# Exchanging the two column parts of layer two, and ranking both of them without adds of part three in between

### Which function is being tuned?

```python
h = relu(layernorm(x))
neigh = segment_sum(h[src], dst, 3125)                  # layer one: rows by src, added at dst
x = x + relu(relu(((1 + eps) * h + neigh) @ W1 + b1) @ W2 + b2)
h = relu(layernorm(x))
weights = einsum('rb,bio->rio', coefficients, bases)    # 16 relations
out = h @ w_self.T
for r in range(16):                                     # layer two: rows by dst and type, added at src
    msg += where(edge_type == r, h[dst] @ weights[r], 0)
x = x + out.at[src].add(msg)
```

### What does the change do?

The part EARLY of layer two takes columns 160 to 399 and LATE columns 0 to 159; the widths stay. RANK_GROUPS goes from 6 to 0, so that ranking LATE follows ranking EARLY directly and the groups of part three all run beside EARLY's sort.

```diff
-SORTS = [..., (1, 0, 240, 4, 5, 6), (1, 240, 160, 4, 5, 6)]
+SORTS = [..., (1, 160, 240, 4, 5, 6), (1, 0, 160, 4, 5, 6)]
...
-RANK_GROUPS = 6
+RANK_GROUPS = 0
 BESIDE = [(0, 0), (0, 19), (0, 31), (RANK_GROUPS, 47), (0, 24)]
```

More of the change, by code:

```diff
@@ L24 @@
 EP = N_EDGES // EC
-SORTS = [(0, 0, 72, 4, 4, 13), (0, 72, 128, 4, 4, 11), (0, 200, 200, 2, 4, 26), (1, 0, 240, 4, 5, 6), (1, 240, 160, 4, 5, 6)]
+SORTS = [(0, 0, 72, 4, 4, 13), (0, 72, 128, 4, 4, 11), (0, 200, 200, 2, 4, 26), (1, 160, 240, 4, 5, 6), (1, 0, 160, 4, 5, 6)]
 EARLY, LATE = 3, 4
```

### What does the profiler show before the change?

One profiled execution on the slowest core, in us unless ns is written; L12 is line 12 of the kernel. 1 busy time (PEld: TensorE's weight loads), 2 busy tenths in 40 slices (PEclk: granted clock), 3 DMA queues, 4 the chain that ended last, 5 costly groups with the idle time before them and its releaser, 6 DMA issues.

```text
span 1203.2 us, 15327 instructions
## 1 busy us (share of the span) xinstructions
PE 952.2 (79%) x3911; PEld 523.7 (44%) x3911; DVE 799.7 (66%) x2360; ACT 469.9 (39%) x1383; POOL 819.3 (68%) x815
## 2 busy tenths in 40 slices
PE   4777657987760759976679998999999998769686
PEld 2443324543330647755544444555544443223233
DVE  7895558965569989994643443888866665445343
ACT  7443312654310018883414333777732211112122
POOL 0177767777767777777742457777777777777773
PEclk9688877999885879996879999999999999999999
DMA  4443432443332434544318886111112112121112
GB/s 102 125 136 107 137 93 76 144 132 112 110 97 79 123 101 145 179 129 128 111 46 256 261 274 198 49 47 47 47 49 52 51 52 51 52 53 51 53 51 76
DMA packets 53238, 125.84 MB, mean 105 GB/s; under 512 B 15984, under 2 KB 26881, under 8 KB 52777
## 3 DMA queue, kind: packets, MB, share of 16 engines
q0 software_dynamic: 32512, 66.55, 20.8%
q1 hardware_dynamic: 19873, 55.94, 14.5%
q10 hardware_dynamic: 770, 2.37, 0.6%
HBM read 70.59 MB, written 54.20 MB: 104 GB/s over the span
## 4 chain that ended last, share of the span: by engine, by line
POOL 24%; PE 19%; DVE 14%; issue 8%; DMA 2%; ACT 2%; SPq 0%; ACTq 0%; POOLq 0%; DVEq 0%
POOL gathered L546 21%; PE ps L1303 8%; PE ps L1411 5%; POOL gathered L520 4%; DVE scratch L975 3%; DVE node_hot L1054 3%; PE ps L1250 2%; DVE spare L873 2%; DMA gathered<-h_table,row_of 1%; PE ps L1272 1%; PE ps L1274 1%; DVE gathered L970 1%; PE ps L1308 1%; DVE gathered L965 1%; DMA z_table<-spare 1%
## 5 line engine op out<-in xcount | busy, mean ns | idle before, releaser
L520 POOL DMA_INDIRECT gathered<-h_table,row_of x416 | 424.4, 1020 | 191.1 <-issue 120.1
L546 POOL DMA_INDIRECT gathered<-z_table,row_of x392 | 393.2, 1003 | 174.0 <-issue 116.7
L1303 PE MATMUL ps<-node_hot,spare 128*128 128x506 f32 x864 | 385.1, 600 | 45.0 <-ACT spare L698 41.6
L1054 DVE TENSOR_SCALAR node_hot<-iota_f,key_of 128x506 f32<-128x506 f32 x432 | 223.7, 531 | 164.8 <-PE ps L1303 158.0
L1308 PE MATMUL ps<-node_hot,gathered 128*128 128x506 bf16 (+1 forms) x1248 | 247.0, 356 | 103.5 <-DMA gathered<-h_table,row_of 76.0
L1303 PEld LDWEIGHTS ps<-node_hot,spare 128*128 128x128 f32 x864 | 162.1, 192 | 251.2 <-issue 251.2
L1308 PEld LDWEIGHTS ps<-node_hot,gathered 128*128 128x128 bf16 x1248 | 127.7, 106 | 206.8 <-issue 142.7
L698 ACT COPY spare<-gathered 128x128 f32 x432 | 98.1, 295 | 260.6 <-SPq L494 196.8
L612 ACT ACTIVATE scratch<-scratch,code_b 125x208 f16<-125x208 f16 (+1 forms) x328 | 114.3, 430 | 175.3 <-DVE scratch L991 175.3
L621 ACT ACTIVATE gathered<-gathered,code_b 125x128 f16<-125x128 f16 x240 | 103.8, 517 | 153.6 <-DVE gathered L965 153.6
L1054 DVE TENSOR_SCALAR node_hot<-iota_h,key_of 128x506 bf16<-128x506 f16 (+1 forms) x416 | 107.3, 330 | 22.7 <-PE ps L1308 22.4
(11 more groups left out here) (227 smaller groups left out, 710.4 us busy)
## 6 DMA issues: line engine op xcount, KB each, us to landing
z_table<-spare SPq DMA_DIRECT2D x50, 448.0 KB
z_table<-zeros_z SPq DMA_DIRECT2D x23, 896.0 KB
gathered<-h_table,row_of POOLq DMA_INDIRECT x416, 2.9
gathered<-z_table,row_of POOLq DMA_INDIRECT x392, 2.6
z_table<-spare SPq DMA_DIRECT2D x50, 52.0 KB
z_table<-zeros_z SPq DMA_DIRECT2D x23, 104.0 KB
h_table<-gathered SPq DMA_DIRECT2D x1, 1092.0 KB
w_table<-spare SPq DMA_DIRECT2D x2, 512.0 KB, 7.6
```

The lines of the kernel that those rows point to most:

```text
L520: pool.indirect_dma_start(place.rearrange("p j d -> p (j d)"), None, h_table, bass.IndirectOffsetOnAxis(ap=row_of[s][:, k:k + 1], axis=0)) ...
L546: pool.indirect_dma_start(whole_rows[0:n, k % RING_SLOTS, :], None, z_table, bass.IndirectOffsetOnAxis(ap=row_of[s][0:n, c:c + 1], axis=0) ...
L1054: V.tensor_scalar(node_hot_of[s][:, n % HOTS[s], :], (iota_f if s >= EARLY else iota_h)[:, 0:WIDE[s]], key_of[s][:, k:k + 1], None, ALU.is ...
L1303: last = T.matmul(psf[:, bass.ds(offs[i], WIDE[s])], stage[:, n % STAGES, :], node_hot_of[s][:, n % HOTS[s], :], start=False, stop=False, ...
```

### How fast was the old version?

| what | value |
|---|---|
| median of three runs | 1209.87 us |
| profiled execution, its own time | 1205.0 us |
| span in the trace of that execution | 1203.2 us |
| GpSimd busy | 819.3 us (68% of the span), 815 instructions |
| layer one's gathers (L520) | 416, mean 1020 ns; 120.1 us of "issue" between them |
| layer two's gathers (L546) | 392, mean 1003 ns; 116.7 us of "issue" between them |
| L546, longer waits, all at L533 (store milestones) | 55.8 us in 4 |
| L520, waits for adds (PE L1308) | 5.8 us in 19, none over 0.3 us |
| layer two's adds (PE L1303) | 864 matmuls, 385.1 us; 45.0 us idle before them, 41.6 of it for staged rows (ACT L698) |
| DMA engines busy, 640 to 735 us | 0.81 to 0.94 in stretches of 15 to 20 us |

### What was expected?

The prediction took GpSimd's gathers to bound both layers and summed 1209.87 + 26 (layer one's stall) - 28 (layer two's waits removed) to about 1208 us, range 1193 to 1222 us.

### Faster or slower?

About level: a run takes 0.4% less time than it did.

The changed kernel took 1205.81 us (median of 20 runs, 1197.0 to 1209.9) against 1210.18 us before (20 runs beside them). The ratio is 0.996, 95% interval 0.9941 to 0.998: 2.4 to 7.1 us faster (1210.18 times one minus the ends). The profiled execution took 1203.07 us and its span is 1201.2 us (before: 1203.2 us).

The account below looks back on a forecast made before the run.

Parts of the forecast that it names:

- +26 and -28: Whole kernel: layer one ends about 26 us later, TensorE in layer two gets back 28 us of its 41.6 us idle.
- GpSimd's gathers bound both layers: Both layers: GpSimd issues a gather about every 1.25 us, waits for almost nothing else, so any stall moves the end.
- the ring fills and GpSimd stands about 26 us: Layer one, part three: with no adds until both ranks are done, GpSimd stands from about 416 to 442.6 us.
- 52 gathers of room in the ring: Layer one's ring holds 13 groups, 52 gathers; part three's 53rd, at 416.63 us, needs its first group added.
- The 4.83 us of one-hots: VectorE drops this work between the ranks and restarts at about 438.6 us instead of 443.42 us.
- released just in time: Layer one before the change: the first group of part three was added just in time for the gather at 416.63 us.
- the 4 us from VectorE's return to the next gather: Layer one: the gather needing the first group after VectorE's restart at 443.42 us went out at 447.54 us.
- the waits of 10.55 and 20.16 us go: Start of layer two: with the columns exchanged, GpSimd runs through from its first gather without these waits at store milestones.
- over 21 chunks of tiles 0 and 1, over 69 of tiles 0 to 5: Layer two, columns 240 to 399: must hold this many, from totals of 31 and 94 with all tiles alike.
- TensorE can follow: Layer two: TensorE, idle 41.6 us for staged rows, can follow GpSimd's earlier gathers; 28 us counted.
- The way to slower: Start of layer two: extra gathers on DMA engines 0.81 to 0.94 busy delay TensorE's adds; a third of gain lost, 1218 us.

### Why was the prediction right?

The main cause of the small gain: two effects of about 25 us on the same limiting engine, GpSimd, almost cancel. Ranking both parts of layer two without adds of layer one between them costs 24.5 us when done alone (1234.68 against 1210.19 us), the exchange of layer two's column parts saves 27.1 us when done alone (1183.14 us), and the whole change took 1205.81 us against 1210.18 us. The forecast was 1208 us, from +26 and -28.

*GpSimd's gathers bound both layers.* Borne out. Before the change GpSimd issued a gather about every 1.25 us, and of its waits within the two runs of gathers only three were over 5 us: 7.0 us for layer one's second part, and 10.55 and 20.16 us for the table. Each change to its waits came out in the time nearly one for one: in the runs of one half alone, a stall of 26.07 us cost 24.5 us, and waits of 30.7 us taken away gave 27.1 us. The Trainium skill, page "Perfetto Trace Analysis", section "What 'DMA-bound' means", lists this as one way to be DMA-bound: the issuing engine's track is solid with DMA slices, and a slice is the making of descriptors, not the moving of data. The trace fits it: in layer two a gather's slice lasts 946 ns at the median, the engine's next one follows after 0.30 us, its data land 2.6 us after issue, and between 820 and 1180 us the DMA engines are only about 0.2 busy; what GpSimd does within a slice no run shows.

*Without the six groups of adds, the ring fills and GpSimd stands about 26 us.* The stall was borne out, two readings behind it were not exact. The prediction counted 52 gathers of room in the ring; the whole change stalled for 24.62 us at the 53rd gather of layer one's third part, the ranks alone for 26.07 us. That the ring's room sets it was shown by giving the ring two more groups, with all else as in the change: the stall fell to 15.11 us and the time to 1195.01 us. The 4.83 us of one-hots that VectorE no longer does ahead of the second rank only shorten the stall: VectorE came back to the one-hots 87.9 us after part three's first gather, before the change 92.9 us.

The prediction took the 53rd gather to have been released just in time before the change, since the profile names an add beside its pause of 0.30 us. It was not: by the same trace the adds that it needs (twelve matmuls, three for each of four chunks) ran from 409.75 to 411.96 us, 4.7 us before the gather started at 416.63 us. The stall came all the same, as the change moves these adds behind 442.53 us, far more than 4.7 us. And the 4 us from VectorE's return to the next gather were read off a gather that had gone out with the usual pause, which gives only an upper bound: they were 2.3 us in the whole change (442.53 to 444.79 us) and 3.5 us with the ranks alone (437.89 to 441.37 us).

*The exchange gives the part of layer two that is gathered first (EARLY) the tiles that are stored first, so that the waits of 10.55 and 20.16 us go.* Borne out, and it could be read from the trace before: where the second and the third milestone were first waited for bounded how few early tiles the first 240 columns held, and the rest had to lie in the columns behind them. How many lie there was an estimate that takes all tiles to be equally common (over 21 chunks of tiles 0 and 1, over 69 of tiles 0 to 5). Counted in the reference's inputs with its default seed, columns 160 to 399 hold 27.5 and 71.6 chunks' worth of such edges, columns 0 to 239 only 5.3 and 22.7. After the change no gather of layer two but the first waited over 0.3 us. With the exchange kept and only those two waits put back (10.78 and 19.20 us), the kernel took 1212.07 us, ratio 1.0014 (0.9988 to 1.004).

*TensorE can follow.* Borne out: its idle time for staged rows in layer two fell from 41.6 to 14.5 us, 27.1 us that it had to give. More waits taken from GpSimd here would, by an estimate, soon meet TensorE: from 820 to 1180 us it is now busy 346.6 of 360 us, before the change 318.9 us. No run tried it.

*The way to slower, extra gathers stretching the table's stores.* It did not come: the table's matmuls took 105.3 us from first to last against 104.9 us.

The terms were off by 1 to 2 us each (26 for 24.5, 28 for 27.1), less than the intervals of the two runs (20.1 to 30.4 us slower, 23.4 to 33.4 us faster). In the two profiled executions both sides were larger than forecast, 31.4 us later and 33.3 us less: beside the stall and the waits, layer one started 0.6 us later and its gathers were busy 3.7 us longer, the wait for the first store was 3.0 us longer, and layer two's gathers were busy 3.3 us less. The prediction has none of these, and no run shows their cause; that they nearly cancelled too is luck. The 2 us between the forecast and the measured median are within what single runs of either kernel scatter (1197.0 to 1209.9 us after, 1200.84 to 1214.82 us before), and no cause is claimed for them.

### What carries over to other kernels?

When one engine issues nearly without pause, look for every place where it would have had to wait and didn't, and read how long before that its condition was met: here the adds that a gather needed had ended 4.7 us before it, so moving them back by some 30 us had to stall it. That slack stands in the rows of the engine that does the adds; the profile's naming of an add beside the gather's pause of 0.30 us did not show it. A change with two parts that act on one such engine is two changes: forecast each, and time each alone, since a result near zero can hide a gain of 27 us. And order work that waits for a producer by the producer's order: which milestone each group waited for told where the early data lay.

### What did the runs show that was not expected?

GpSimd's pace in gathers was the same in two stretches in which the DMA engines were very unequally busy: 16 gathers in 20 us with the engines 0.91 to 0.93 busy (a gather every 1.25 us), while the table was being stored at 287 to 293 GB/s in all, and before the change gathers 1.25 us apart from 350 us on, at a DMA share of 0.35. The two stretches gather from different tables, and no run changed the load of the DMA engines alone.
